# Indices in two loads, first transposes feature by feature, an inner product moved, a copy moved

### Which function is being tuned?

```python
e = stack([tbl_f[ids[:, f]] for f in range(16)], axis=1)      # 2048 x 16 x 256
xk = e
for i in range(3):
    z = einsum('bfe,bge->bfge', e, xk).reshape(B, 256, 256)
    z = relu(einsum('bcl,oc->bol', swapaxes(z, 1, 2), Ws[i]) + bs[i][None, :, None])
    z = sum(z, axis=-1)                                        # B x 16
    outs.append(z)
    xk = broadcast_to(z[:, :, None], (B, 16, 256))
h = concatenate([concatenate(outs, axis=1), dense_ctx], axis=1)
h = maximum(h @ W_top1 + b_top1, 0)
h = maximum(h @ W_top2 + b_top2, 0)
y = h @ W_top3
```

### What does the change do?

The indices come in two loads, tile 0's columns first; the gathers of tile 0 wait for the first alone, and each of them has its own semaphore. TensorE transposes tile 0 feature by feature as each lands (both halves), and block 3 of tile 0 after two contractions rather than around one. VectorE makes tile 0's inner products of block 1 after the first two pair products, and those of blocks 2 and 3 where those of 1 to 3 were. At the end ScalarE copies the tower's input before its first sum, and the other tower steps have other places between the sums.

```diff
-JOBS_AT = (3, 4, 5, 6), (0, 3, 5, 7)
+JOBS_AT = (0, 4, 5, 6), (0, 4, 6, 7)
...
+        first_rows = [sem(f"first_rows{f}") for f in range(F)]
...
-            pool.wait_ge(idx_loaded, 16)
+            pool.wait_ge(first_idx_loaded, 16)
...
-                        ).then_inc(rows_loaded[t % 2][k], 16)
+                        ).then_inc(rows_loaded[t % 2][k] if t else first_rows[f], 16)
...
             gather(0, block_order(0))
+            pool.wait_ge(idx_loaded, 16)
             gather(1, block_order(1))
...
-            sp.dma_start(idx[:], ids).then_inc(idx_loaded, 16)
+
+            sp.dma_start(idx[:, 0:F], ids[:, 0:F]).then_inc(first_idx_loaded, 16)
+            sp.dma_start(idx[:, F:NB * F], ids[:, F:NB * F]).then_inc(idx_loaded, 16)
...
                 for n in by_vector(t):
+                    if t == 0 and n == NC:
+                        dve.wait_ge(xt_ready, 2 * NC)
+                        for d in range(1, FB):
+                            inner_product(nc.vector, 0, d, 1, 2).then_inc(first_inner_ready, 1)
                     if t == 0 and n == 2 * NZ:
                         dve.wait_ge(xt_ready, NK * NC)
                         for d in range(1, FB):
-                            inner_product(nc.vector, 0, d, 1, NK).then_inc(first_inner_ready, 1)
+                            inner_product(nc.vector, 0, d, 2, NK).then_inc(first_inner_ready, 1)
...
+            def first_transposes(k):
+
+                for i in range(FB):
+                    pe.wait_ge(first_rows[FB * k + i], 16)
+                    for c in range(NC):
+                        if k == 2 and i == 0:
+                            pe.wait_ge(xt_ready, turn(0, 0, c))
+                        if k == 3 and i == 0:
+                            pe.wait_ge(pair_ready, pair(0, 0, 1, c))
+                        done = nc.tensor.transpose(x_bank(k, c)[:, P * i:P * (i + 1)],
+                                                   gathered[:, 0, FB * k + i, P * c:P * (c + 1)], ident[:])
+                        if i == FB - 1:
+                            done.then_inc(block_done, 1)
...
             for k in range(3):
-                for c in range(NC):
-                    transposes(0, k, c)
+                first_transposes(k)
...
                     contract(t, 0)
-                    transposes(t, 3, 0)
-                transposes(t, 3, 1)
-                contract(t, 1)
+                    contract(t, 1)
+                    first_transposes(3)
+                if steps:
+                    transposes(t, 3, 1)
+                    contract(t, 1)
```

More of the change, by code:

```diff
@@ L164, in tower @@
         ps_x, ps_pairs, ps_misc, ps_z = ps[0:4], ps[4], ps[5], ps[6:8]
+        first_idx_loaded = sem("first_idx_loaded")
         idx_loaded = sem("idx_loaded")
@@ L641, in _ @@
             pe.wait_ge(ident_loaded, 16)
+            def first_transposes(k):
[10 more added lines that the diff above has]
+                            done.then_inc(block_done, 1)
             def transposes(t, k, c):
                 r = t % 2
-                pe.wait_ge(rows_loaded[r][k], 16 * FB * (t // 2 + 1))
+                pe.wait_ge(rows_loaded[r][k], 16 * FB * ((t + 1) // 2))
                 if k == 2:
@@ L650, in transposes @@
                     pe.wait_ge(pair_ready, pair(t, 0, 1, c))
-                elif t:
+                else:
                     pe.wait_ge(pair_ready, pair(t - 1, k + 1, k + 2, c))
@@ L711, in contract_inner @@
                 else:
-                    pe.wait_ge(first_inner_ready, 2 * (FB - 1))
+                    pe.wait_ge(first_inner_ready, 3 * (FB - 1))
                 for part in range(2):
```

### What does the profiler show before the change?

The page is one execution under the profiler, slowest core; times in us unless marked ns, Lnnn a source line. Parts: engine busy times, 40 slices in busy tenths (PEclk is TensorE's granted clock), DMA queues, the critical chain, the costliest instruction groups (busy, mean ns, idle before and its releaser), DMA issues.

```text
span 583.4 us, 11125 instructions
## 1 busy us (share of the span) xinstructions
PE 506.6 (87%) x4116; PEld 231.1 (40%) x4116; DVE 550.7 (94%) x310; ACT 491.6 (84%) x1468; POOL 467.1 (80%) x311
## 2 busy tenths in 40 slices
PE   1699788888889898998989899898989989898977
PEld 1344343333434443443434344343434434343434
DVE  1799999999999999999999999999999999999884
ACT  1344989898998999899999989999998999999864
POOL 6778978889797988979798887979788897998320
PEclk9999999999999999999999999999999999999979
DMA  3533032130303122030312213031221303010000
GB/s 94 157 90 101 15 105 65 52 94 19 109 19 92 55 64 83 28 109 10 103 44 74 73 39 108 9 106 32 82 65 51 95 20 108 21 38 10 2 0 0
DMA packets 16228, 35.56 MB, mean 61 GB/s; under 512 B 7272, under 2 KB 7791, under 8 KB 16175
## 3 DMA queue, kind: packets, MB, share of 16 engines
q0 software_dynamic: 12288, 33.57, 20.0%
q1 hardware_dynamic: 3886, 1.28, 0.9%
HBM read 34.83 MB, written 0.01 MB: 60 GB/s over the span
## 4 chain that ended last, share of the span: by engine, by line
PE 31%; POOL 25%; DVE 22%; issue 12%; ACT 10%; DMA 0%; DVEq 0%; POOLq 0%; ACTq 0%
POOL gathered L263 15%; DVE prods L352 13%; PE ps L684 12%; POOL inner L238 9%; DVE zprods L371 8%; PE ps L654 6%; PE ps L782 6%; ACT zprods L516 5%; PE ps L729 3%; PE ps L774 2%; PE ps L716 2%; ACT zprods L531 2%; ACT xt L457 1%; ACT relus L484 1%; DMA idx<-in_ids 0%
## 5 line engine op out<-in xcount | busy, mean ns | idle before, releaser
L352 DVE TENSOR_TENSOR prods<-ps,xt 128x2048 f32<-128x2048 f32 x190 | 423.5, 2281 | 6.7 <-ACT xt L457 6.7
L263 POOL DMA_INDIRECT gathered<-in_tbl,idx x256 | 245.5, 959 | 78.4 <-issue 72.7
L516 ACT ACTIVATE zprods<-zprods,bias_sb 128x256 f32<-128x256 f32 x476 | 236.3, 508 | 0.0
L684 PE MATMUL ps<-prods,w_sb 128*32 128x512 f32 x1520 | 205.0, 605 | 21.1 <-DVE prods L352 21.0
L238 POOL TENSOR_TENSOR inner<-xt 128x3072 f32<-128x3072 f32 (+2 forms) x45 | 204.7, 4583 | 2.7 <-ACT xt L457 2.3
L654 PE MATMUL ps<-ident,gathered 128*128 128x128 f32 x512 | 84.0, 290 | 39.0 <-DVE prods L352 21.4
L371 DVE TENSOR_TENSOR zprods<-ps,u_sb 128x2048 f32<-128x2048 f32 (+1 forms) x60 | 112.9, 1881 | 3.5 <-ACT zt L525 3.5
L457 ACT ACTIVATE xt<-ps 128x512 f32<-128x512 f32 x128 | 75.4, 590 | 34.6 <-PE ps L654 34.6
L654 PEld LDWEIGHTS ps<-ident,gathered 128*128 128x128 f32 x512 | 57.1, 147 | 112.1 <-issue 101.2
L516 ACT ACTIVATION_READ_ACCUMULATOR zprods<-zprods,bias_sb 128x1 f32 x476 | 95.8, 201 | 0.0
L729 PEld LDWEIGHTS ps<-pick_sb,relus 128*128 128x128 f32 x544 | 66.8, 191 | 53.4 <-ACT relus L484 32.0
(11 more groups left out here) (49 smaller groups left out, 197.0 us busy)
## 6 DMA issues: line engine op xcount, KB each, us to landing
gathered<-in_tbl,idx POOLq DMA_INDIRECT x256
wt<-in_w_top SPq DMA_DIRECT2D x1, 512.0 KB, 4.3
idx<-in_ids SPq DMA_DIRECT2D x1, 128.0 KB, 2.2
zt<-in_dense SPq DMA_DIRECT2D x1, 128.0 KB, 3.8
wt<-in_w_top SPq DMA_DIRECT2D x1, 128.0 KB, 3.9
squares<-in_w_row SPq DMA_DIRECT2D x1, 128.0 KB
out_y<-y SPq DMA_DIRECT2D x5, 1.5 KB
ident<-in_identity SPq DMA_DIRECT2D x1, 64.0 KB, 1.9
```

The costliest lines, as they stand in the source:

```text
L263: pool.indirect_dma_start(out=gathered[:, t % 2, f, :], out_offset=None, in_=tables[f], in_offset=bass.IndirectOffsetOnAxis(ap=idx[:, F * ...
L352: nc.vector.tensor_tensor(piece(prods[:, pair(t, f, g, c) % RING, :]), over_f(x_bank(g, c)[:, :]), over_g(columns(t, f, c)), ALU.mult).the ...
L516: last = nc.scalar.activation(z, z, ACT.Relu, bias=bias12_sb[:, o:o + 1], accum_out=zt[:, s, O + o:O + o + 1])
L684: last = nc.tensor.matmul(ps_pairs[ROWS * q:ROWS * (q + 1), :], w0_sb[:, part, c, :], made[:, BANK * q:BANK * (q + 1)], start=(part == c = ...
```

### How fast was the old version?

| | before |
|---|---|
| time, median of 3 | 584.87 us |
| profiled execution, its time | 585.18 us |
| profiled execution, its span | 583.4 us |
| busy PE, DVE, ACT, POOL | 506.6, 550.7, 491.6, 467.1 us |
| POOL gathers (L263) | 256, mean 959 ns, 72.7 us of "issue" before them |
| chain that ended last | PE 31%, POOL 25%, DVE 22%, issue 12%, ACT 10% |

### What was expected?

The prediction took GpSimd's gathers and inner products to bound the kernel up to 175 us, and the tail as a chain of its own: 584.9 - 1.1 (head) - 1.4 (tail) = 582.4 us, range 580.4 to 584.6 us.

### Did it help?

New time over old: 0.9972, so close to no change.

The kernel after takes 584.23 us (median of 20 runs, 581.66 to 586.87), the kernel before 585.61 us in 20 runs beside it: a ratio of 0.9972, 95% interval 0.9959 to 0.9985, that is by the ratio 1.6 us less. The profiled execution has a span of 582.2 us against 583.4 us.

A forecast was written before the change was run, and what follows sets the result against it.

The forecast's parts named there:

- The tail, 1.4 us: Kernel's end: with the copy ahead of the sums, TensorE starts about 1.4 us sooner and VectorE follows by the same.
- VectorE's 2 us at the start are slack: Kernel's start: VectorE gains about 2 us, which counts only as far as GpSimd moves too.
- The indices of tile 0 in a load of their own, 0.3 us: Kernel's start: the first gather waits 0.3 us less for its indices, with a sixteenth of the bytes.
- GpSimd's stall, 0.8 us less: Gather at 36.15 us: VectorE's inner products hold GpSimd up; two thirds of that work should cost about 0.8 us less.
- Head 1.1 us: Kernel's start: GpSimd's two gains, 0.3 us on the indices and 0.8 us on the stalled gather, save 1.1 us.
- The feared slower end of 588 us: TensorE's first work and tower run longer at low clock, ScalarE's sums start late: about 3 us more; slower, chance 0.06.

The follow-up runs named there:

- the tail alone: The kernel before with only the new places of the tower steps: 585.98 us against 586.49 us, ratio 0.9977.
- the head alone: The changed kernel with the tower steps at their old places: 587.17 us against 586.49 us for the kernel before, ratio 1.0011.

### Why was the prediction right in its time and wrong in its head?

The forecast was 582.4 us, 0.4% less; measured were 584.23 us and 0.28% less, near the upper end of the forecast's range (580.4 to 584.6 us). The main cause of the measured outcome is the tail, the kernel's end: with the new places of the tower steps (`JOBS_AT`) alone the kernel took 0.9977 of the time before (0.9956 to 0.9997; 1.3 us less), and with all the rest of the change but not these it took 1.0011 (0.9992 to 1.0031; no gain). The forecast had put 1.4 us on the tail and 1.1 us on the head; the second term, for the kernel's start, fell away; the time came out in the range on the first alone.

**The tail, 1.4 us: right in its mechanism.** ScalarE copies the tower's input first, TensorE starts the tower 1.1 to 1.5 us sooner, and VectorE's wait for ScalarE's sums shrinks from 1.41 to 0.28 us. From VectorE's last layer product to the start of the last layer it takes 10.7 to 10.8 us in the traces of all four kernels that have the new places (the whole change, the tail alone, and two variants of the whole change at its start), and 11.9 us in both that have the old: 1.1 to 1.2 us, somewhat under the forecast. What follows depends on TensorE's clock and varies more than the gain itself: to the end of the span 26.6 us in two of the four traces and 28.9 us in the other two, against 28.3 and 27.8 us with the old places.

**VectorE's 2 us at the start are slack: right.** At 39.34 us VectorE was 1.47 us ahead of before, and it then waited 1.96 us, until 50.18 us, for ScalarE's copies of tile 1.

**The indices of tile 0 in a load of their own, 0.3 us: too small.** They came after 1.64 us instead of 2.23 us, and the first gather started 0.60 us sooner.

**GpSimd's stall, 0.8 us less: wrong.** GpSimd's gathers take longer where VectorE multiplies inner products from SBUF, and the change moved a third of VectorE's longest group of them to an earlier place. The forecast counted the shorter group and not the stall of the piece that was moved. The gathers' excess over 0.95 us each, summed over those that meet such a group, is 2.70 us before and 2.69 us after: 0.6 us less in the later group, 0.2 us more at block 0, and 0.38 us new at the moved piece. The new 0.38 us falls between the gathers of tile 0's last blocks, so that its last gather started at 22.37 us, as before (22.39 us). The Trainium skill's page "SBUF — State Buffer", section "SBUF: two separate sides", says that a VectorE instruction with two inputs in SBUF takes the pair of ports that it shares with GpSimd under an exclusive lock against a GpSimd instruction that reads SBUF, and that the other is blocked meanwhile. The traces before and after agree in that the gathers, which read their indices from SBUF, stretch just there, by 0.21 to 2.08 us; beside VectorE's pair products, which have one input in PSUM, they keep their 0.95 us.

**Head 1.1 us, "only as far as GpSimd moves too": the step that failed.** The forecast took GpSimd for the only bound of the first tiles, because the chain of waits named nothing else up to 175 us. TensorE stood right behind it: in the trace before the change ScalarE's copies of TensorE's transposes, which GpSimd's first inner products (tile 1) need, were ready at 55.68 us, and GpSimd came at 55.95 us; in the other trace of that start, taken with the tower steps alone moved, GpSimd already waited 2.11 us for them. The change delayed TensorE by two things together. First, block 1's earlier transposes released the loads of the dense features and the tower's weights at 15.47 us instead of 16.90 us, in the midst of block 2's gathers; the last of block 2's rows landed 4.58 us after their gather began and were transposed at 21.60 us, though that gather started 0.42 us sooner than before. With those loads held back until block 3 was transposed, the rows were transposed at 19.70 us, and the product of tile 0's copies with the second weights (`make_u`) started at 26.58 instead of 28.13 us. Second, block 3 was transposed after two contractions (3.64 us) and not after one (1.94 us); with block 3 ahead of the second contraction `make_u` started 0.96 us sooner beyond what that execution's earlier rows explain. Against the kernel before the late rows alone were no delay, as the contractions began 0.50 us sooner even so; they took away the lead that would have paid for the new order. With either one put right, `make_u` started at 26.5 to 26.6 us, against 27.06 us before the change, and GpSimd's inner products of tile 4 at 160.4 us, against 161.58 us: in those two traces 1.2 us are gained, about what the forecast had put on the head. With the whole change GpSimd's first inner products waited 1.10 us for the copies, and its 0.60 us from the indices were lost. These are single traces, and two traces of the same start differ by 1.9 us; the timed runs show that the head gave nothing, but do not separate these two variants from the whole change. The page "DMA: Bandwidth & Descriptors" of the Trainium skill, section "Issuing engines are not separate DMA queues", says that DMAs started by ScalarE, SyncE or GpSimd run on the same 16 DMA engines and interleave. The trace agrees: the 16 DMA engines were busy 0.99 of the time from 20 to 22 us, and 0.34 with the loads held back.

The feared slower end of 588 us, by TensorE's first work and the tower running longer at the low clock and ScalarE's sums starting late, did not come: the tower's first matmuls took 5.48 us before and after, and VectorE's wait for the sums shrank. A part of it did come at the start, where two contractions and block 3's transposes took 4.91 us instead of 4.10 us, as more of them ran at the slower rate (8 matmuls of a contraction took 1.94 us at the one rate and 1.07 us at the other).

It stays open how much of the head's spread from one execution to the next is TensorE's clock and how much the rows' arrival: two traces of the same code at the start differ by 1.9 us, and both things differ in them.

### What carries over to other kernels?

When the chain of waits runs through one engine, look at how long before each of its steps the next best releaser was done: a margin of 0.27 us on the other side means that a delay there eats the gain. Look at it in more than one execution: in another trace of the same start this margin was a wait of 2.11 us. A load that waits for "step k is done" moves with step k; if step k is made faster, ask which transfer it now meets, and tie loads that nobody needs soon to a later step. A piece of work that is put into one engine's wait takes its side effects along: here its stall on another engine came to the very gathers that were to be hurried.

### What did the runs show of the hardware?

TensorE's granted clock makes the same code differ from one execution to the next by more than the change: the same tail took 26.6 us in one trace and 28.9 us in another. In the tail it falls to 0.50 and comes back, at slightly different times. From the windows of the kernel after, whose TensorE was busy 2.00 of 2.00 us from 561.56 us on until the clock rose:

```profile
557.56:559.56 2.00, 1.85 (x12) 1.46 (x13) 2.00 (x10) 1.93 (x8) 0.51 (x1) 0.78 0.00 0
565.56:567.56 2.00, 2.00 (x4) 0.83 (x3) 1.72 (x6) 1.30 (x4) 1.20 (x1) 0.50 0.00 0
567.56:569.56 2.00, 2.00 (x5) 1.05 (x4) 2.00 (x3) 1.93 (x8) 0.73 (x1) 0.66 0.00 0
569.56:571.56 2.00, 2.00 (x7) 1.14 (x6) 1.97 (x10) 1.19 (x6) 0.00 (x0) 1.00 0.00 0
```

In the two longer of the four traces with the new places of the tower steps it fell a second time, at the very end: with the loads held back, TensorE was busy 1.16 us of the 2 us from 573.96 us, and the clock was 0.50 in the 2 us after; the last tower's wide matmuls took 3.13 us instead of 1.99 us. In the trace of the head alone a stretch of the same 1.16 us busy was not followed by a fall, so these rows give no rule.

At the start the granted clock's column reads 1.00 throughout, although the same contraction of 8 matmuls took 1.94 us first and 1.06 us a few microseconds later: there the rate has to be read from the durations.
